# Moving the second layer's edge networks and key channels into the first layer's two gather stages

### Which function is being tuned?

```python
h = relu(layernorm(x))
# layer 0: two hops; W (128x64), rel (64x64)
e = leaky_relu(sum((concat(emb[head], emb[tail]) @ W) * rel[type]), 0.2)   # head = src, tail = dst
alpha = softmax of e over the edges of one head
emb = normalize(segment_sum(emb[tail] * alpha) + emb)

# layer 1: sh = edge_attr_8 (8 per edge), inv = edge_attr_64 (64 per edge)
key_net = gelu(gelu(inv @ Wk1) @ Wk2) @ Wk3        # 64 * (1 + 8) outputs per edge
k0 = x_src * key_net[:, :64]
k1 = (x_src[:, :, None] * sh[:, None, :]) * key_net[:, 64:].reshape(-1, 64, 8)
scal = concat(q * k0, einsum("ed,eds,es->ed", q, k1, sh))     # q = x[dst]
logit = scal @ W_logit                              # 4 heads
value_net = gelu(gelu(inv @ Wv1) @ Wv2) @ Wv3       # used after the softmax over dst
```

### Which lines change?

The key network, the hidden layer of the value network and the key channels depend on the edges' attributes alone. They move from `l1a` into the two hops' gather stages: each iteration of two groups there also does one group of layer 1, half of the groups in either hop. The eight channels of each key are summed by matmuls, with the hidden layer multiplied by the squared attributes (1 MB broadcast from DRAM per group) on DVE. The result `kk` goes to DRAM, and `l1a` reads it back. In the hops the transposed one-hots are now built by DVE from a broadcast row load, and the matmuls with them are three of bf16 in place of one of f32. In the three gather stages named above, the gathers are written out with their indices read in place, and in `l3a` they write into their final tile. The preparation gets 444 more small transfers on ScalarE's queue, for the squared attributes by tile.

```diff
...
         @block.gpsimd
         def _(pool):
...
+            for g in range(GROUPS):
+                h = g % RING
+                if g >= RING:
+                    pool.wait_ge(s_used, g - 1)
+                    pool.wait_ge(s_keep, g - 1)
+                for k in range(U):
+                    nc.gpsimd.indirect_dma_start(
+                        out=R[h][:, k, :], out_offset=None, in_=c.table,
+                        in_offset=bass.IndirectOffsetOnAxis(ap=c.recS[:, g * U + k, 1:2], axis=0)).then_inc(s_g[h], 16)
+
+        @block.sync
+        def _(sp):
+            def source_rows(g, h):
+                sp.wait_ge(s_ht, g + 1)
+                sp.dma_start(loc[h][:], c.locS_dram[ds(g * W, W)].partition_broadcast(P)).then_inc(s_loc[h], 16)
+
+            def edges(n):
+
+                e0 = some(nc, SP, c.edge0, (base + n) * U, U, E)
+                for k in range(U):
+                    sp.dma_start(ea[:, k * P:(k + 1) * P], a["l1_edges"][:, ds(e0[k], P)]).then_inc(s_ea, 16)
+
+            def harmonics(n):
+
+                rows = c.sh2[:, ds((base + n) * W, W)]
+                for b in range(2):
+                    sp.dma_start(u[b * D:(b + 1) * D, :, :], rows[b:8:2, :].partition_broadcast(D)).then_inc(s_sh, 16)
+
+            def iteration(i):
+                source_rows(i * RING + 1, 1)
+                sp.wait_ge(s_kd, i + 1)
+                harmonics(i + 1)
+                sp.wait_ge(s_kc, i + 1)
+                sp.dma_start(c.keys[:, ds((base + i) * W, W)], kk[:]).then_inc(s_ks, 16)
+                sp.wait_ge(s_av, i + 2)
+                sp.dma_start(c.hidden[:, ds((base + i + 1) * W, W)], gv).then_inc(s_hs, 16)
+                if hop == 0:
+                    sp.dma_start(clear[:, ds(i * CLEAR, CLEAR)].rearrange("p (a f) -> p a f", a=3),
+                                 bc(c.zeros[:, None, 0:CLEAR // 3], [P, 3, CLEAR // 3])).then_inc(s_clear, 16)
+                sp.wait_ge(s_m1, i + 3)
+                edges(i + 3)
+                source_rows(i * RING + 2, 0)
+
+            clear = c.adj.rearrange("(p f) a -> p (f a)", p=P)
+            source_rows(0, 0)
+            edges(0)
+            harmonics(0)
+            for n in range(1, 3):
+                sp.wait_ge(s_m1, n)
+                edges(n)
+            sp.wait_ge(s_av, 1)
+            sp.dma_start(c.hidden[:, base * W:(base + 1) * W], gv).then_inc(s_hs, 16)
+            with sp.Fori(0, ITERS) as i:
+                iteration(i)
+            sp.wait_ge(s_ks, 16 * ITERS)
+            sp.wait_ge(s_hs, 16 * (ITERS + 1))
+            sp.wait_ge(s_sh, 32 * (ITERS + 1))
+            sp.wait_ge(s_ea, 16 * U * (ITERS + 3))
+            sp.wait_ge(s_loc[0], 16 * (ITERS + 1))
+            if hop == 0:
+                sp.wait_ge(s_clear, 16 * ITERS)
 
         @block.scalar
         def _(act):
             A = nc.scalar
 
...
+            def keep(i, h):
+                act.wait_ge(s_g[h], (i + 1) * (16 * U))
+                A.copy(G[:, ds((i * RING + h) * U, U), :], R[h][:, :, 0:D]).then_inc(s_keep, 1)
+
+            def first_gelu(n):
+                act.wait_ge(s_m1, n + 1)
+                A.activation(g1[:], ps_m[:], ACT.Gelu_apprx_tanh).then_inc(s_a1, 1)
+
+            def second_gelu(n, again):
+                act.wait_ge(s_m2, n + 1)
+                A.activation(gk[:], ps_g[:], ACT.Gelu_apprx_tanh).then_inc(s_a2, 1)
+                if again:
+                    act.wait_ge(s_hs, n * 16)
+                A.activation(gv, ps_v, ACT.Gelu_apprx_tanh).then_inc(s_av, 1)
+
+            def iteration(i):
+                keep(i, 0)
+                act.wait_ge(s_kd, i + 1)
+                if not isinstance(i, int):
+                    act.wait_ge(s_ks, i * 16)
+                A.copy(kk[:], ps_k[:]).then_inc(s_kc, 1)
+                second_gelu(i + 1, True)
+                first_gelu(i + 2)
+                keep(i, 1)
+
+            first_gelu(0)
+            second_gelu(0, False)
+            first_gelu(1)
+            iteration(0)
+            with act.Fori(1, ITERS) as i:
+                iteration(i)
 
         @block.vector
         def _(dve):
             V = nc.vector
 
...
+            def turned_onehot(h, loads):
+                dve.wait_ge(s_loc[h], loads * 16)
+                V.tensor_scalar(HT[h][:], loc[h][:], c.iota_p[:, 0:1], None, ALU.is_equal).then_inc(s_ht, 1)
+
+            def outer(i):
+                dve.wait_ge(s_a2, i + 1)
+                dve.wait_ge(s_sh, (i + 1) * 32)
+                for n in range(4):
+                    V.tensor_tensor(u[:, n, :], u[:, n, :], gk[:], ALU.mult).then_inc(s_u, 1)
+
+            def scores(i, h):
+                g = i * RING + h
+                dve.wait_ge(s_s, g + 1)
+                turned_onehot((h + 1) % RING, i + 1 + (h + 1) // RING)
+                v = Chain(dve, s_v, g * 4)
+                v.link(V.tensor_tensor(one[:], bc(c.iota[:, None, 0:D], [P, U, D]),
+                                       bc(typ[:, ds(g * U, U)].unsqueeze(2), [P, U, D]), ALU.is_equal))
+                dve.wait_ge(s_g[h], (i + 1) * (16 * U))
+                V.tensor_tensor(S[:], ps_s[h], R[h][:, :, D:], ALU.add).then_inc(s_used, 1)
+                dve.wait_ge(s_used, g + 1)
+                v.link(V.tensor_tensor(S[:], S[:], one[:], ALU.mult))
+                v.link(V.tensor_reduce(e[:], S[:], AX.X, ALU.add))
+                v.link(V.scalar_tensor_tensor(L[:, ds(g * U, U), 0], e[:], 0.2, e[:], ALU.mult, ALU.max))
+
+            dve.sem_inc(s_ht, RING)
+            turned_onehot(0, 1)
             with dve.Fori(0, ITERS) as i:
+                outer(i)
                 for h in range(RING):
...
+                    scores(i, h)
 
         @block.tensor
         def _(pe):
             T = nc.tensor
...
+
+            def first_layer(n):
+                pe.wait_ge(s_ea, (n + 1) * (16 * U))
+                T.matmul(ps_m[:], W1[:], ea, start=True, stop=True).then_inc(s_m1, 1)
+
+            def second_layer(n):
+                pe.wait_ge(s_a1, n + 1)
+                T.matmul(ps_g[:], W2[0:D, 0:P], g1[0:D, :], start=True, stop=True)
+                T.matmul(ps_v, W2[D:P, P:P + D], g1[D:P, :], start=True, stop=True).then_inc(s_m2, 1)
+
+            def key_rows(i, read):
+                if read:
+                    pe.wait_ge(s_kc, i)
+                pe.wait_ge(s_a2, i + 1)
+                apart(pe, c.s_apart)
+                T.matmul(ps_k[0:D, :], K3[0:D, 4, :], gk[0:D, :], start=True, stop=True)
+                for n in range(4):
+                    pe.wait_ge(s_u, i * 4 + n + 1)
+                    last = T.matmul(ps_k[D:P, :], K3[:, n, :], u[:, n, :], start=(n == 0), stop=(n == 3))
+                last.then_inc(s_kd, 1)
+
+            def source_scores(g, h, blk, read):
+                pe.wait_ge(s_ht, g + RING + 1)
+                if read:
+                    pe.wait_ge(s_used, g - 1)
+                for k in range(U):
+                    last = rows_of_slots(T, ps_s[h][:, k, :], HT[h][:, k * P:(k + 1) * P], T1, blk[k])
+                last.then_inc(s_s, 1)
+
+            def iteration(i):
+                read = not isinstance(i, int)
+                both = blocks_at(nc, PE, c.blkS, i * RING, RING)
+                source_scores(i * RING, 0, both[0:U], read)
+                key_rows(i, read)
+                second_layer(i + 1)
+                source_scores(i * RING + 1, 1, both[U:], read)
+                first_layer(i + 2)
+
+            first_layer(0)
+            second_layer(0)
+            first_layer(1)
+            iteration(0)
+            with pe.Fori(1, ITERS) as i:
...
         @block.gpsimd
         def _(pool):
-            gather(nc, c, pool, c.rows_flat, R, idx, s_idx, s_g)
+            for g in range(GROUPS):
+                h = g % RING
+                if g >= RING:
+                    pool.wait_ge(s_g[h], (g // RING) * (16 * U))
+                for k in range(g * U, (g + 1) * U):
+                    nc.gpsimd.indirect_dma_start(
+                        out=G[:, k, :], out_offset=None, in_=c.rows_flat,
+                        in_offset=bass.IndirectOffsetOnAxis(ap=src[:, k:k + 1], axis=0)).then_inc(s_g[h], 16)
 
         @block.sync
         def _(sp):
@@ -1022,24 +1165,14 @@
...
         @block.gpsimd
         def _(pool):
...
+            for g in range(GROUPS):
+                h = g % RING
+                if g >= RING:
+                    pool.wait_ge(s_z, g - 1)
+                    pool.wait_ge(s_G[h], (g // RING) * 16)
                 for k in range(U):
...
+                    nc.gpsimd.indirect_dma_start(
                         out=R[h][:, k, :], out_offset=None, in_=c.rows_flat,
...
+                        in_offset=bass.IndirectOffsetOnAxis(ap=src[:, g * U + k:g * U + k + 1], axis=0)).then_inc(s_g[h], 16)
+
+        @block.sync
+        def _(sp):
+            def node_rows(g, h):
+                sp.wait_ge(s_ht, g + 1)
```

(190 more changed lines are left out.)

353 lines of the change are left out of this document (77 added, 276 removed).

### What does the profiler show before the change?

One profiled execution on the slowest core, in us unless ns is written; L12 is line 12 of the kernel. 1 busy time (PEld: TensorE's weight loads), 2 busy tenths in 40 slices (PEclk: granted clock), 3 DMA queues, 4 the chain that ended last, 5 costly groups with the idle time before them and its releaser, 6 DMA issues. The chain is left out here.

```text
span 5857.7 us, 97937 instructions
## 1 busy us (share of the span) xinstructions
PE 3876.0 (66%) x18809; PEld 2739.4 (47%) x18810; DVE 3449.9 (59%) x8114; ACT 1410.8 (24%) x4866; POOL 3164.6 (54%) x3519
## 2 busy tenths in 40 slices
PE   0333335554965555959999994888888576444488
PEld 0333324444864443934444442555555533444487
DVE  8877754444544444656666665888888123333353
ACT  0000002221112221112222222777777100111111
POOL 0377727776027775017777773888888002666600
PEclk9999999999655555559999996999999587555555
DMA  0232224442001112013333342111111164222300
GB/s 20 38 58 54 54 57 149 146 127 44 0 24 49 49 49 37 0 49 92 92 92 93 91 92 35 33 33 33 32 34 30 78 252 148 68 69 67 63 0 6
DMA packets 417497, 371.80 MB, mean 63 GB/s; under 512 B 221199, under 2 KB 333391, under 8 KB 412206
## 3 DMA queue, kind: packets, MB, share of 16 engines
q1 hardware_dynamic: 269358, 282.27, 16.4%
q0 software_dynamic: 83840, 87.88, 8.5%
q10 hardware_dynamic: 64256, 1.13, 0.6%
HBM read 290.07 MB, written 80.89 MB: 63 GB/s over the span
## 5 line engine op out<-in xcount | busy, mean ns | idle before, releaser
L907 POOL DMA_INDIRECT l3aR<-rows,l3aidx x440 | 429.5, 976 | 596.0 <-ACT l3aidx L1031 471.0
L1535 ACT ACTIVATE l1vxs<-l1vxa,l1val 128x64 f32<-128x64 f32 x2640 | 649.0, 395 | 225.2 <-POOL l1vxa L1498 225.2
L555 POOL DMA_INDIRECT l0a1R<-table,l0a1idx x440 | 444.0, 1009 | 413.1 <-ACT l0a1idx L567 304.7
L1870 POOL DMA_INDIRECT recS_dram<-rbuf,idx x416 | 416.7, 1002 | 356.2 <-DVE idx L2031 240.2
L555 POOL DMA_INDIRECT l0a0R<-table,l0a0idx x440 | 432.9, 984 | 207.0 <-issue 125.9
L1510 POOL DMA_INDIRECT adj<-l1vent,l1ventI x440 | 441.9, 1004 | 122.5 <-issue 116.7
L1241 POOL DMA_INDIRECT l1aR<-rows,l1aidx x444 | 431.3, 971 | 122.3 <-issue 122.3
L1621 PE MATMUL l1vps_s<-l1vY,l1vH 128*128 128x291 f32 x1760 | 493.6, 422 | 0.7 <-DVE l1acc L1569 0.7
L1415 PE MATMUL l1aps_d<-l1K,l1ag 64*128 64x512 f32 x880 | 485.5, 632 | 1.8 <-DVE l1am L1373 1.8
L1103 PE MATMUL l3ps<-l3aR,l3aH 128*128 128x128 f32 x880 | 226.9, 439 | 321.7 <-ACT l3aR L1041 321.7
L1373 DVE TENSOR_TENSOR l1am<-l1aps_d,l1sh 128x512 f32<-128x512 f32 x440 | 301.8, 690 | 196.9 <-PE l1aps_d L1415 190.4
(11 more groups left out here) (579 smaller groups left out, 8134.4 us busy)
## 6 DMA issues: line engine op xcount, KB each, us to landing
l2A<-adj SPq DMA_DIRECT2D x39, 1600.0 KB, 14.7
adj<-zeros SPq DMA_DIRECT2D x40, 1000.0 KB, 5.2
l1aloc<-loc_dram SPq DMA_DIRECT2D x111, 256.0 KB, 3.4
l3aloc<-loc_dram SPq DMA_DIRECT2D x111, 256.0 KB
row<-in_src_by_tile SPq DMA_DIRECT2D x106, 256.0 KB
l1aea<-in_l_edges SPq DMA_DIRECT2D x444, 32.0 KB
l_G<-l1aR SPq DMA_DIRECT2D x110, 128.0 KB
l_hidden<-l1ag SPq DMA_DIRECT2D x110, 128.0 KB, 2.3
```

The source lines that it names most:

```text
L555: nc.gpsimd.indirect_dma_start(out=R[h][:, k, :], out_offset=None, in_=c.table, in_offset=bass.IndirectOffsetOnAxis(ap=idx[h][:, k:k + 1], ...
L907: nc.gpsimd.indirect_dma_start(out=R[h][:, k, 0:D], out_offset=None, in_=table, in_offset=bass.IndirectOffsetOnAxis(ap=idx[h][:, k:k + 1], ...
L1535: last = A_.activation(view[:, s, :], xa[h][:, k, :], ACT.Copy, scale=val[:, ds(at + k, 1), 1 + s:2 + s].rearrange("p a f -> p (a f)"))
L1870: last = nc.gpsimd.indirect_dma_start(out=c.recS_dram, out_offset=bass.IndirectOffsetOnAxis(ap=idx[h][:, k:k + 1], axis=0), in_=rbuf[h][:, ...
```

### How long did it take before?

| what | before |
|---|---|
| time, median of 3 runs | 5858.86 us (5826.88 to 5859.18) |
| profiled execution: time, span | 5859.42 us, 5857.7 us |
| busy shares PE, DVE, ACT, POOL | 66%, 59%, 24%, 54% |
| multiply of 128x512 f32 on DVE (`l1am`) | 690 ns |
| load of one group's one-hot rows (`l1aloc`), 256 KB, issue to landing | 3.4 us |
| edge records issued by ScalarE's queue in the preparation, 440 transfers | 309.89 us, from 114.39 us on |
| next work of ScalarE after these | at 785.57 us |

### Did it help?

Slower: a run takes 18.2% more time than it did.

The kernel became slower: 6914.12 us (median of 4 runs, 6906.28 to 6921.11) against 5858.79 us (median of 4 runs), a ratio of 1.1823 with a 95% interval of 1.1781 to 1.1864. The direction was forecast; the size, +1055 us, was almost three times the +361 us forecast and lies outside the forecast's 5900 to 6500 us.

The account below looks back on a forecast made before the run. The prediction took each hop iteration to be bound by a loop through several engines, `l1a` by buffer reuse and `l3a` by GpSimd's issues. It summed 5859 - 366 + 730 = 6223, say 6220 us, 8 times in 10 between 5900 and 6500.

Parts of the forecast that it names:

- The loop: Hops: each two-group iteration becomes a loop through several engines, about 17 us against 10.6; 715 us more over 110 iterations.
- a fall to GpSimd's issue pace: `l3a`: a group falls from 5.8 us to the issue bound of 5 us, 80 us less.
- The 15 us put for splitting the tables: Added cost of splitting the tables, 15 us on top of the hops' 715 us.
- the saving in `l1a`: `l1a` without networks: buffer reuse after four issues, landing and store, two buffers, about 6 us a group, 286 us less.
- one-hot and scores, to the first product: Hops' loop: VectorE builds the one-hot (0.4 us) and finishes the group's scores (2.1 us).
- second layer, scores, first layer: Hops' loop: second layer 2.2 us, the other group's scores 0.5 us, first-layer matmul 1.1 us.
- The fourth part: Hops' loop: after the first-layer matmul, offsets and four edge loads precede the one-hot row load's issue, 3.7 us.
- The worst term: Hops' loop: VectorE makes four products in 2.6 us, and the last key matmul takes 1.1 us.
- the lower clock: Hops: with TensorE at half clock, the loop would be longer than about 17 us; no size given.
- The second term: Hops' loop: the one-hot row load lands 3.4 us after its issue.
- the added preparation transfers fit behind the scatters: Preparation: the added transfers are hidden behind the scatters; no time added for them in the sum.
- 730 - 366: Whole kernel: 730 us added (715 hops, 15 tables) less 366 us saved (286 in `l1a`, 80 in `l3a`).

### Why the slowdown was foreseen and its size was not

**The main cause of the slowdown.** In the two hops of layer 0 each iteration became a loop of waits: a first-layer matmul, the edge loads that wait for it, the one-hot row load issued behind these in the same queue, VectorE's one-hot, scores and products, the key matmuls, the second layer, the first-layer matmul again. An iteration takes 23.5 us in the first hop and 20.9 us in the second, against 10.6 and 10.8 us before, and the hops take 1261 us longer. Shown by an experiment: with the row load alone moved to the front of the iteration's transfers, the kernel took 6183.5 us instead of 6914.1, 731 us less; the hops were then still 529 us longer than before. Leaving out 1 MB of transfers per iteration instead, with the order kept, gained only 115 us, so bytes moved were not the main cause; no engine was busy above 60% of the hops.

The queue's part is seen in one turn: the row load's buffer was free at 3004.36 us, the load was issued at 3020.58, directly behind four edge loads. The Trainium skill's page "DMA: Bandwidth & Descriptors" says, under "Anatomy of one DMA — SWDGE (gpsimd) path", that the transfer engines do not wait on semaphores: a wait is made by the issuing sequencer before dispatch. That section is about transfers that GpSimd issues, while this load is issued by SyncE's queue. By that rule a wait written for one transfer holds back all those written after it, and the trace agrees, with 16.2 us here.

**What was right.** The loop was named, step by step, and it is the one that runs. In `l3a`, the gather stage of layer 3, a fall to GpSimd's issue pace was to give 80 us and gave 62: 5.3 us a group instead of 5, with a gather issued every 1.30 us. The 15 us put for splitting the tables came: four VectorE instructions of 1.82 us stand ahead of each hop.

**Right by luck: the saving in `l1a`**, the gather stage of layer 1. The forecast said that with the networks gone a gathered buffer would be reused after four issues, a landing and a store to DRAM, 6 us a group and 286 us less in all. A group takes 6.0 us and 335 us came (the pace before was read as 8.6 us from a stretch in the middle; the whole stage gives 9.0). But another wait sets that pace. In 620 us of the stage GpSimd waited 8.8 us for the store, while VectorE stood idle 441.7 us for the one-hot row load. It is the hops' fault again: the row load stands in the queue behind the key load, which waits for VectorE's product with the keys. At the median it is 1.7 us from a one-hot to the end of that product, 0.7 us to the row load's issue and 3.4 us to the next one-hot, together about the 5.9 us of a group. What `l1a` would take with this load moved forward was not tried.

**What was mis-sized: the loop.** It was put at 17 us. One turn in either hop, from 2005.53 and from 3003.88 us, by the starts in the timeline (the first-layer matmul by its end):

| part of the loop | forecast | first hop | second hop |
|---|---|---|---|
| one-hot and scores, to the first product | 2.5 | 3.07 | 3.07 |
| products and key matmuls, to the second layer | 3.7 | 6.94 | 6.14 |
| second layer, scores, first layer | 3.8 | 3.63 | 3.63 |
| first layer to the row load's issue | 3.7 | 4.42 | 3.86 |
| row load's issue to the next one-hot | 3.4 | 4.67 | 4.02 |
| sum | 17.1 | 22.73 | 20.72 |

Over all turns the medians are 23.2 and 20.5 us. The fourth part was put at 3.7 us, but the rows that the forecast read it from give 3.88.

The worst term is the key matmuls: they were expected to keep up with VectorE's products and end 1.1 us after the last. From the end of the products to the second layer it is 3.65 us in the second hop's turn and 4.45 us in the first's. In the second hop's turn TensorE had stood idle for 8.2 us when its work began at 3004.6. The weight loads of the key matmuls follow each other at 0.85 us while the granted clock is 0.50 (the level of 1.2 GHz), and at 0.43 us once it is 1.00 (2.4 GHz), from about 3011 us on. With the row load moved forward and the harmonics load left out, one turn had a granted clock of 1.00 through this whole part, and it took 4.32 us in place of 6.14. By these two turns, an estimate, the lower clock is about 1.8 of the 2.4 us that this term was short. The forecast named the lower clock as a risk and left it out of its sum. The rest comes at the full clock too: every product feeds two matmuls, 0.86 us at that pace, and VectorE makes a product every 0.62 us. The Trainium skill's page "TensorE: Matmul & The Clock Gate", under "What's actually happening", says that the throttled state is the default and activity releases it; the trace agrees in this turn, with 0.50 after the idle time and 1.00 later in the work. It does not agree everywhere: from 1500 to 1600 us of the kernel before, in the weighted sums of the first hop, TensorE was busy all the time and the granted clock was 0.50.

The second term is the row load: 3.4 us was its landing in `l1a`. In the first hop it shares the transfers with 1 MB of harmonics and the zeros, and its median landing is 5.1 us; without the harmonics it is 3.2 us.

**What was wrong: "the added preparation transfers fit behind the scatters".** They do not: +196 us. The forecast put them at nothing and gave them no price. ScalarE had no other work from 424 to 786 us in the kernel before; at the edge records' 0.70 us each, 444 transfers would have taken about 313 us and have fitted (an estimate from these times). They cost 1.22 us each, 541.8 us in all, and end at 971.6 us. With two plain copies in their place the kernel took 6721.0 us, 193 us less.

**The sum.** Forecast: 730 - 366 = +364 us. Measured: hops +1261, preparation +196, `l1a` -335, `l3a` -62, all else about -8. The miss is the hops (+531) and the preparation (+196), less what `l1a` gave beyond the forecast.

**A second loop lies close behind.** With the row load moved forward an iteration still took 15.5 us and the kernel 6183.5 us, 5.5% above the kernel before: the products are made in place in the tile that the 1 MB load fills, so a load waits for the key matmuls before it, and the next products for the load (8.7 us from issue to use, 6.0 us of products and matmuls). With the row load moved and the 1 MB load left out as well, which leaves out work that the kernel needs, it took 5888.9 us (one run), 0.5% above the kernel before. So the saving in the later stages was real, but it took the removal of both loops to come back near the time before.

### What carries over to other kernels?

Before work is moved into a stage that is paced by one engine, write out the loop that one iteration will make through engines and queues, with a landing for each load, and compare that sum with the pace; busy shares do not show it. In a queue shared by many transfers, put the load whose buffer comes free first at the front: here its place in the order was worth 731 us, and leaving out a megabyte an iteration 115 us. When a number comes true, look which wait gave it: `l1a` had the forecast pace from another cause. Idle time on a queue is room for transfers only at the price of the transfers themselves, taken from one of the same shape.

### What did the hardware show that was not expected?

- Copies of eight rows of 512 bytes within DRAM, issued by ScalarE's queue, took 1.22 us each, longer than loads of 128 records of 16 bytes into 128 partitions, 0.71 us each from the same queue.
- Within one iteration TensorE's key matmuls ran at two paces, weight loads 0.85 us apart at a granted clock of 0.50 and then 0.43 us, half of that, at 1.00.
- The profile's clock column can mislead early in a trace. Before the change it gave 1.00 for the first hop's gather and 0.50 for the second's, but the same 128x128 f32 weight loads and their matmuls took 333 and 421 ns at the median in both hops. In the later stage `l1v`, where the column gave 1.00 too, weight loads of that shape took 190 ns on average. In the kernel after the change the column gave 1.00 from 830 to 975 us, where TensorE ran nothing. So the first hop most likely ran at the lower clock as well.
